# An attention layer whose q and k are projected by tokens and transposed, instead of by features

## What was changed

The tokens become the stationary side of the q and k projections and the weights the moving side: four groups of 128 tokens with three products of 128 columns each, where there were three products of 512 columns. The result has tokens on the partitions. ScalarE squares q and k in one instruction, VectorE sums the squares over each head's 64 features along the free dimension, and the roots are taken of a 128x16 tile. VectorE normalises, and TensorE transposes the normalised q and k of the next pair back (four 128x128 transposes for each), from where they are split into high and low. The matmuls with the block of ones are gone from the steps. The weights of the last key tile are 2 columns wide, and its scores fill 2 partitions. The bank of the sums becomes a third work bank that the transposed q, the transposed k and the softmax sums take in turn. The third chunk of scores moves to the end of the step, and its exponentials, masks and the rest of the additions into the next step; `added` has two buffers.

```diff
-            def sum_squares(c, what, v):
-                use_norm(c, what, v)
-
-                pe.wait_ge(squared, c.pair(v) * 2 + (1 if what == "q" else 2))
-                pe.matmul(ps_norm[:], ones2[:], (r_q if what == "q" else r_k)[:], start=True, stop=True) \
-                    .then_inc(norm_filled, 1)
...
             def project(c, v):
-                u = v % PAIRS
-                o = use_work(c, "q", v)
...
-                product(o, [w[:, 128 * u:128 * u + 128] for w in w_q], [t[:] for t in xnT]).then_inc(work_filled[0], 1)
...
+                cols = slice(128 * (v % PAIRS), 128 * (v % PAIRS) + 128)
+                for what, weights, src, lead in (("q", w_q, xnT, 0), ("k", w_k, xlnT, NNULL)):
+                    o = use_work(c, what, v)
...
+                    for t in range(TT):
+                        at = lead + 128 * t
+                        mm = product(o[:, 128 * t:128 * t + 128], [x_[:, at:at + 128] for x_ in src],
+                                     [w[:, cols] for w in weights])
+                    mm.then_inc(filled(c, what, v), 1)
+
+            def turn(c, what, v):
...
+                transposes(use_work(c, what, v), lambda t: src[:, 128 * t:128 * t + 128], work_filled[TURN])
...
-                    tiles = [k_hi[:, u, 128 * kt:128 * kt + 128], k_lo[:, u, 128 * kt:128 * kt + 128],
-                             k_hi[:, u, 128 * kt:128 * kt + 128], k_rows[:, at_keys:at_keys + 128]]
+                    end = min(128 * kt + 128, KEYS)
+                    tiles = [k_hi[:, u, 128 * kt:end], k_lo[:, u, 128 * kt:end],
+                             k_hi[:, u, 128 * kt:end], k_rows[:, at_keys:at_keys + end - 128 * kt]]
...
-                            o = ps_scores[:, (k + half) % 4, at:at + QN[kt]]
+                            o = ps_scores[0:end - 128 * kt, (k + half) % 4, at:at + QN[kt]]
...
             def squares(c, v):
...
+                act.activation(sq[:], ps_work[:, 0:2, :], ACT.Square).then_inc(squared, 1)
+
+            def roots(c, v):
+                act.wait_ge(reduced, c.pair(v) + 1)
+                act.activation(ln_ss[:], ss[:], ACT.Ln).then_inc(ss_ln, 1)
+                act.wait_ge(ss_ln, c.pair(v) + 1)
+                act.activation(r_qk[:], ln_ss[:], ACT.Exp, scale=-0.5).then_inc(rooted, 1)
...
+            def reduce_squares(c, v):
+
+                dve.wait_ge(squared, c.pair(v) + 1)
+                dve.tensor_reduce(ss[:], sq[:].rearrange("p w (g d) -> p (w g) d", d=DH), AX.X, ALU.add).then_inc(reduced, 1)
...
             def body(c):
                 for u in STEPS:
+                    if c.ahead(u + 1):
+                        turn(c, "qT", u + 1)
                     if c.ahead(u + 2):
                         if u + 2 == PAIRS:
                             x_turned(c)
                         project(c, u + 2)
                     scores(c, u, 0)
-                    if c.ahead(u + 2):
-                        sum_squares(c, "q", u + 2)
                     scores(c, u, 1)
+                    if c.ahead(u + 1):
+                        turn(c, "kT", u + 1)
                     if c.behind(u - 1):
                         weigh(c, u - 1)
                     fill(c, c.place(MIDDLE, u))
-                    if c.ahead(u + 2):
-                        sum_squares(c, "k", u + 2)
-                    scores(c, u, 2)
                     fill(c, c.place(LATE, u))
+                    fill(c, c.place(END, u))
                     if c.behind(u - 1):
                         sums(c, u - 1)
-                    fill(c, c.place(END, u))
+                    scores(c, u, 2)
```

More of the change, by code:

```diff
@@ L81, in bank_uses @@
 def bank_uses(first, last):
-    w0, w1, norm = [], [], []
+    a, b, c = [], [], []
     for u in STEPS:
+        if u + 1 < PAIRS or not last:
+            c += [("qT", u + 1)]
         if u + 2 < PAIRS or not last:
[L88 to L92, removed]
-        if u > 0 or not first:
[L94 to L100, removed]
+            a += [("q", u + 2)]
+            b += [("k", u + 2)]
+        if u + 1 < PAIRS or not last:
+            c += [("kT", u + 1)]
+        a += slot(MIDDLE, u, first, last)
+        b += slot(LATE, u, first, last) + slot(END, u, first, last)
+        if u > 0 or not first:
+            c += [("sum", u - 1)]
+    return [a, b, c]
+USES_PRO = [[("xT", 1), ("q", PAIRS), ("q", PAIRS + 1)],
+            [("null", 0), ("xT", 0), ("k", PAIRS), ("k", PAIRS + 1)],
+            [("v0", 0), ("qT", PAIRS), ("kT", PAIRS), ("v0", 1)]]
 USES_TAIL = [[("xd", 0)], [("f", 0)], [("sum", PAIRS - 1)]]
-NORM = 2
+TURN = 2
 class Body:
@@ L127, in w @@
     def w(self, *key):
-        bank = 0 if key in self.uses[0] else 1
-        assert key in self.uses[bank]
+        bank = next(i for i, uses in enumerate(self.uses) if key in uses)
         return self._at(bank, key), bank
@@ L139, in n @@
     def n(self, *key):
-        return self._at(NORM, key)
+        return self._at(TURN, key)
     def place(self, table, u):
@@ L236, in layer @@
         xnT = split("xnT", [128, N])
-        k_hi, k_lo = split("k", [128, PAIRS, KCOLS])
+        k_hi, k_lo = split("k", [128, PAIRS, KEYS])
         q_hi, q_lo = [[sb(f"q_{part}{s}", [128, N], F32R) for s in range(2)] for part in ("hi", "lo")]
-        k_rows = sb("k_rows", [128, PAIRS * KEYS + 128], F32R)
+        k_rows = sb("k_rows", [128, PAIRS * KEYS], F32R)
         q_rows = [sb(f"q_rows{s}", [128, N], F32R) for s in range(2)]
         v_sb = sb("v_sb", [128, KT, H * DH])
-        r_q, r_k, r_s = sb("r_q", [128, N]), sb("r_k", [128, N]), sb("r_s", [128, N])
-        qn, kn = [sb(f"qn{s}", [128, N]) for s in range(2)], sb("kn", [128, N])
+        r_s = sb("r_s", [128, N])
+        sq = sb("sq", [128, 2, N])
+        ss, ln_ss, r_qk = sb("ss", [128, 4 * TT]), sb("ln_ss", [128, 4 * TT]), sb("r_qk", [128, 4 * TT])
+        qn, kn = [[sb(f"{name}{s}", [128, N]) for s in range(2)] for name in ("qn", "kn")]
         probs = [[sb(f"probs{s}{h}", [128, PW]) for h in range(2)] for s in range(2)]
-        added = [sb(f"added{h}", [128, QN[1]]) for h in range(2)]
+        added = [[sb(f"added{s}{h}", [128, QN[1]]) for h in range(2)] for s in range(2)]
         heads = sb("heads", [128, PAIRS, N])
@@ L277, in layer @@
         w_high, w_low = sem("w_high"), sem("w_low")
-        work_filled = [sem(f"work_filled{i}") for i in range(2)]
-        work_evacuated = [sem(f"work_evacuated{i}") for i in range(2)]
-        norm_filled, norm_read = sem("norm_filled"), sem("norm_read")
+        work_filled = [sem(f"work_filled{i}") for i in range(3)]
+        work_evacuated = [sem(f"work_evacuated{i}") for i in range(3)]
         x_high = [sem(f"x_high{k}") for k in range(2)]
         xn_split = sem("xn_split")
-        squared = sem("squared")
+        squared, reduced, ss_ln, rooted = sem("squared"), sem("reduced"), sem("ss_ln"), sem("rooted")
         root_ready = sem("root_ready")
@@ L440, in _ @@
                     pool.dma_start(q_rows[s][BIAS[half], :], c_qrows).then_inc(rows_in, 16)
-                pool.dma_start(k_rows[BIAS[half], 0:PAIRS * KEYS], c_krows[half].rearrange("r u n -> r (u n)")).then_inc(rows_in, 16)
+                pool.dma_start(k_rows[BIAS[half], :], c_krows[half].rearrange("r u n -> r (u n)")).then_inc(rows_in, 16)
             def mask(c, u, j):
@@ L456, in mask, with add_first, add_rest @@
                                                       base=0, pattern=[[1, width]], channel_multiplier=-1)
+                    if j == 1:
+                        last.then_inc(masked_early, 1)
                     if j == NC - 1:
                         last.then_inc(masked, 1)
[L460 to L472, removed]
+            def add_first(c, u):
+                if c.behind(u - 2):
+                    pool.wait_ge(work_filled[TURN], c.n("sum", u - 2) + 1)
+                for half in range(2):
+                    p, a = probs[u % 2][half], added[u % 2][half]
+                    pool.wait_ge(masked_early, c.pair(u) * 2 + half + 1)
+                    pool.tensor_tensor(a[:], p[:, Q0[1]:N], p[:, PCOL[1]:PCOL[1] + QN[1]], ALU.add).then_inc(adding, 1)
+            def add_rest(c, u):
+                for half in range(2):
+                    p, a = probs[u % 2][half], added[u % 2][half]
+                    pool.wait_ge(masked, c.pair(u) * 2 + half + 1)
+                    for kt in range(2, KT):
+                        at = Q0[kt] - Q0[1]
+                        pool.wait_ge(adding, c.pair(u) * 6 + half * 2 + kt)
+                        pool.tensor_tensor(a[:, at:], a[:, at:], p[:, PCOL[kt]:PCOL[kt] + QN[kt]], ALU.add) \
+                            .then_inc(adding if kt < KT - 1 else summed, 1)
             def search():
@@ L495, in body @@
                 for u in STEPS:
+                    if c.behind(u - 1):
+                        mask(c, u - 1, 2)
+                        add_rest(c, u - 1)
                     mask(c, u, 0)
@@ L499, in body, with tail @@
                     mask(c, u, 1)
```

(91 more changed lines are left out.)

97 lines of the change are left out of this document (41 added, 56 removed).

## The program it belongs to

```python
xn = layernorm(x) * norm_g + norm_b
q = (xn @ Wq).reshape(b, n, 16, 64).transpose(0, 2, 1, 3)
k, v = jnp.split(x @ Wkv, 2, axis=-1)            # each split into 16 heads of 64
k = jnp.concatenate([nk, k], axis=2)             # 2 null keys ahead of 512 keys
v = jnp.concatenate([nv, v], axis=2)
q = _l2norm(q) * q_scale                         # over the 64 features of a head
k = _l2norm(k) * k_scale
sim = jnp.einsum('bhid,bhjd->bhij', q, k) * 8.0 + slopes * bias
sim = jnp.where(causal, -max, sim)
attn = softmax(sim, axis=-1)
out = jnp.einsum('bhij,bhjd->bhid', attn, v).transpose(0, 2, 1, 3).reshape(b, n, 1024)
out = out @ Wout
# then layernorm, residual, and a linear layer on FP6-quantised input, layernorm, residual
```

## Baseline

| what | value |
| --- | --- |
| time, median of 3 | 889.57 us |
| profiled execution: its time / its span | 890.6 us / 889.0 us |
| mean granted TensorE clock | 0.985 of full speed |
| busy: PE / PEld / DVE / ACT / POOL | 829.2 / 515.1 / 569.6 / 585.2 / 500.8 us |
| 400 to 500 us: PE / PEld / DVE / ACT / POOL | 98.62 / 61.67 / 67.86 / 68.76 / 59.06 us |
| the chain that ended last, by engine | PE 86%, DVE 8%, issue 2%, ACT 2% |
| PE in that chain, by line | L735 23%, L750 17%, L715 13%, L695 + L697 + L696 18%, L792 6% |

### One profiled run, no edit

The page is one execution under the profiler, slowest core; times in us unless marked ns, Lnnn a source line. Parts: engine busy times, 40 slices in busy tenths (PEclk is TensorE's granted clock), DMA queues, the critical chain, the costliest instruction groups (busy, mean ns, idle before and its releaser), DMA issues.

```text
span 889.0 us, 19175 instructions
## 1 busy us (share of the span) xinstructions
PE 829.2 (93%) x5907; PEld 515.1 (58%) x5907; DVE 569.6 (64%) x1170; ACT 585.2 (66%) x1095; POOL 500.8 (56%) x1175
## 2 busy tenths in 40 slices
PE   2799999999999999999999999999999999999961
PEld 1355556666575555755666556655557556665551
DVE  5465644777547775578646775487764786447736
ACT  3667875677657867478656777477765786657620
POOL 4066563657545676367645575457753566545940
PEclk9999999999999999999999999999999999999995
DMA  9200000000100001000010001000010000000000
GB/s 171 46 13 1 1 2 1 2 2 1 38 0 0 0 0 36 0 0 0 0 36 0 0 0 36 0 0 0 0 36 0 0 0 0 25 1 1 1 25 12
DMA packets 16083, 10.93 MB, mean 12 GB/s; under 512 B 1580, under 2 KB 15404, under 8 KB 15944
## 3 DMA queue, kind: packets, MB, share of 16 engines
q1 hardware_dynamic: 15510, 8.67, 4.1%
q0 software_dynamic: 512, 1.61, 1.1%
HBM read 8.18 MB, written 2.10 MB: 12 GB/s over the span
## 4 chain that ended last, share of the span: by engine, by line
PE 86%; DVE 8%; issue 2%; ACT 2%; SPq 1%; DMA 1%; DVEq 0%; ACTq 0%
PE ps_scores L735 23%; PE ps_heads L750 17%; PE ps_norm L715 13%; PE ps_work L695 8%; PE ps_work L792 6%; PE ps_work L697 5%; PE ps_work L696 5%; PE ps_norm L766 3%; PE ps_norm L764 2%; PE ps_work L776 2%; DVE kn L1045 1%; DVE g_y L1115 1%; PE ps_work L812 1%; PE ps_scores L792 1%; DVE heads L1070 1%
## 5 line engine op out<-in xcount | busy, mean ns | idle before, releaser
L455 POOL TENSOR_SCALAR_AFFINE_SELECT probs<-probs 128x128 f32<-128x128 f32 (+1 forms) x512 | 144.1, 314 | 256.3 <-ACT probs L538 252.8
L538 ACT ACTIVATE probs<-ps_scores,key_bias 128x512 f32<-128x512 f32 (+2 forms) x384 | 214.6, 610 | 43.1 <-PE ps_scores L735 43.1
L471 POOL TENSOR_TENSOR added<-added,probs 128x258 f32<-128x258 f32 (+2 forms) x384 | 203.6, 530 | 30.1
L750 PE MATMUL ps_heads<-probs,v_sb 128*64 128x512 f32 (+4 forms) x1280 | 156.9, 388 | 3.4 <-DVE heads L1070 3.4
L750 PEld LDWEIGHTS ps_heads<-probs,v_sb 128*64 128x64 f32 x1280 | 84.8, 136 | 86.8 <-issue 76.2
L735 PEld LDWEIGHTS ps_scores<-q_hi,k_hi 64*128 64x128 f32 x640 | 60.3, 185 | 118.4 <-issue 71.5
L467 POOL TENSOR_TENSOR added<-probs 128x386 f32<-128x386 f32 x128 | 112.6, 880 | 20.1 <-PE ps_norm L766 19.7
L735 PE MATMUL ps_scores<-q_hi,k_hi 64*128 64x512 f32 (+4 forms) x640 | 113.6, 351 | 0.0
L735 PE MATMUL ps_scores<-q_rows,k_rows 39*128 39x512 f32 (+4 forms) x640 | 99.1, 305 | 0.0
L735 PE MATMUL ps_scores<-q_hi,k_lo 64*128 64x512 f32 (+4 forms) x640 | 99.0, 305 | 0.0
L735 PE MATMUL ps_scores<-q_lo,k_hi 64*128 64x512 f32 (+4 forms) x640 | 98.9, 305 | 0.0
(11 more groups left out here) (134 smaller groups left out, 1509.2 us busy)
## 6 DMA issues: line engine op xcount, KB each, us to landing
x_in<-in_L_attn_x_dram SPq DMA_DIRECT2D x8, 256.0 KB, 3.1
x<-in_L_attn_x_dram SPq DMA_DIRECT2D x8, 256.0 KB, 3.1
out_dram<-g_s SPq DMA_DIRECT2D x8, 256.0 KB, 2.4
k_rows<-in_krows_dram POOLq DMA_DIRECT2D x2, 626.4 KB, 11.7
heads<-in_L_attn_Wkv_dram SPq DMA_DIRECT2D x2, 512.0 KB, 9.0
heads<-in_L_attn_Wq_dram SPq DMA_DIRECT2D x1, 512.0 KB, 5.7
wout_sb<-in_L_attn_Wout_dram SPq DMA_DIRECT2D x1, 512.0 KB, 15.7
q_rows<-in_qrows_dram POOLq DMA_DIRECT2D x4, 78.0 KB, 7.3
```

The lines of the kernel that those rows point to most:

```text
L455: last = pool.affine_select(out=tk, in_=tk, compare_op=ALU.is_ge, fill=0.0, base=0, pattern=[[1, width]], channel_multiplier=-1)
L471: pool.tensor_tensor(a[:, at:], a[:, at:], p[:, PCOL[kt]:PCOL[kt] + QN[kt]], ALU.add) \
L538: act.activation(probs[u % 2][half][:, p0:p0 + CW[j]], ps_scores[:, k % 4, 0:CW[j]], ACT.Exp, bias=key_bias[:, 2 * u + half:2 * u + half + ...
L750: mm = pe.matmul(ps_heads[HALF[half], Q0[kt]:], v_sb[:, kt, h0:h0 + DH], probs[u % 2][half][:, PCOL[kt]:PCOL[kt] + QN[kt]], start=(kt == 0 ...
```

## Measured

Run time went up by 10.1%.

The kernel after takes 980.52 us (median of 4 runs, 977.2 to 982.69) beside 890.04 us for the kernel before on the same chip: a ratio of 1.1008, 95% interval 1.0978 to 1.1039. The forecast was 832 us, 7% faster.

The account below looks back on a forecast made before the run. TensorE was taken to bound the steps: 1.95 - 1.05 - 0.1 + 0.25, about 1.05 us less a step, 65 us over 62 steps, less 8 us for new waits, gave 832 us, range 812 to 866.

Parts of the forecast that it names:

- The step that failed: In the q and k projections, 24 products of 128 columns at 0.07 us each, 1.7 us, against 1.61 before.
- strongest way to the other side: In the projection, unhidden weight loads: 0.12 us a product, 2.9 us, about 897 us in all; slower had chance 0.09.
- The other terms of the step: On TensorE: two sums of squares removed, 1.95 us; eight transposes added, 1.05; last key tile 0.25 less.
- The 8 us for new waits: Taken back from the gain for new waits, above all in steps with much quantising on DVE.
- the first claim: TensorE bounds the kernel in its steps, busy 98.62 of 100 us, so the sum is made of its pitches.

## Review

### Why the prediction was wrong

The change was forecast at 832 us and took 980.52, beside 890.04 before. There are two causes. The gain on TensorE was eaten by the weights' loads of the short products, and three stalls that the change brought cost 85 us on top: with those three taken out, and all of the change's arithmetic left in, the kernel took 895.38 us. Of the 148.5 us that the forecast missed by, the price of the products makes 69 (1.11 us in each of 62 steps) and the stalls 77 (85, less the 8 that it had allowed).

- **The step that failed: 0.07 us for each 128-column product.** The forecast took the 24 products of a step at 1.7 us. They take 0.11 us each, 2.81 us together, where six 512-column products took 1.61. The kernel before with its products cut to 128 columns alone, same roles and same results, took 986.81 us. A product takes 0.11 us with 64, 128 and 256 columns: it is the load of 128 columns of weights, for with weights of 2 columns a pair of products takes 0.03 us. The forecast had read 0.05 us for a load from score tiles of 128-wide weights, where eight matmuls took 0.39 us; but those are pairs on two halves of the array's rows, whose loads go side by side: the two of a pair start within 0.01 us of each other, so that a pair's 0.10 us is the time of one load and not of two. The right price stood in another row that the forecast used: four transposes, each with a load of 128 columns on all rows, took 0.49 us, 0.12 each. The forecast's own strongest way to the other side, 2.9 us for the projection and some 897 us, was the true one for the engine's work; that it comes so near to 895.38 is in part luck, since it saw neither the stalls nor the slow start.
- **The other terms of the step held.** The two sums of squares gave some 1.95 us back, eight transposes cost 0.99 us (1.05 forecast), and the last key tile fell from 0.49 to 0.18 us (0.25 less was forecast, 0.31 measured); alone on the kernel before it gave 20 us. With the true price of the products these terms add up to -0.07 us for a step. With the stalls taken out, one sequence of eight steps took 103.0 us where it took 104.3 before, 0.16 us less for a step, waits included; 1.05 was forecast.
- **The 8 us for new waits were a guess, and ten times too small.** The forecast looked for them in VectorE's quantising; they came from elsewhere. First, the loop's body grew from 741 to 915 recorded matmuls, and at each jump back TensorE stood for about 2.9 us; with the loop written out these pauses were gone and the time fell by 40 us, to 940.15. Second, the third bank is freed by ScalarE, which in steps 2 and 3 waits for VectorE's layer-norm statistics first; with the logarithm of the sums moved ahead of that the time fell by 36 us, to 944.17. Both together gave 75 us, 905.31. Third, three memsets (1.9 us) fell away with the narrow tile, the loads of the key and query rows started 1.9 us earlier, and the small constants that TensorE waits for came at 22.7 us instead of 14.0; with those loads held back the time fell by another 10 us.
- **The clock more than doubled the price of the pauses.** The pauses at the jump and for the third bank sum to some 31 us; their two repairs gave 75, since after most of the long ones the granted clock was 0.50 for several us. By its mean the clock cost 59 us in the kernel after (0.061 of 975.6) and 15 us with both repaired (0.017 of 904.4), and these 44 us with the 31 make the 75. The forecast held the clock at 1.00 and had no term for it.
- **What held was the first claim,** that TensorE sets the steps: 0.31 us less for the last key tile of a step took 20 us off the whole, as 64 x 0.31 says, and the pauses taken away came off the time with the slow clock behind them.

What stays open: why the pause at the jump back is about 2.9 us in the kernel after and 1.0 to 1.6 us in the kernels with short products alone; which pauses bring the clock down, for with the loop written out a pause of 1.31 us at 407 us was not followed by a fall; and why, with all three stalls taken out, the clock first rises at 56.0 us where it did at 23.3, and the first values are weighed 12.7 us later than before. That late start is more than the 5 us by which this kernel still trails.

### What to carry to other kernels

Before products are cut shorter, price the load of each one's weights by itself: cutting 512 columns into 256 cost nothing here beyond the loop's pauses, and cutting into 128 cost 96 us, pauses and slower clock among them. Read a pitch from instructions that fill the same rows of the array as those you plan, since two halves load side by side and look twice as cheap; the transposes of such a kernel can be such rows. When a busy engine's loop gets more instructions, or takes a buffer from an engine that works in strict order, look at the jump back and at what stands ahead of the release in that engine's program; and when setup work is dropped, look at which loads start earlier for it.

### What the runs showed of the hardware

- At full clock an fp32r product with its own 128-column weights takes 0.11 us with 64, 128 or 256 columns, and 0.23 us with 512; at half the clock it took 0.21 us with 64 and with 128; weights of 2 columns in the score tiles take 0.03 us for a pair of matmuls.
- A loop whose body has 741 recorded matmuls jumped back without a pause and with 18 packets on the queue q8 in the whole run; one with some 789 paused for 1.06 to 1.58 us at each jump and fetched 64 packets.
- The granted clock fell to 0.50, the 1.2 GHz level, after TensorE had stood for 1.38 us and for 2.84 us between short products, and with 64-column products it fell with no pause over 0.36 us ahead, to a mean of 0.812. Once up, with 128-column products and no long pause it stayed at 1.00.
- Holding 1.6 MB of loads back behind the small constants brought the first matmul from 22.8 to 12.1 us, and the kernel 10 us.
